# Layer 0 of a four-layer gated cross-attention kernel: other banks for the score groups, and another order of scores, products and copies

**Profiler page.** How to read it: one execution, slowest core, us unless ns; L and a number is a source line. 1 busy time by engine, 2 the same in 40 slices (tenths; PEclk the granted TensorE clock), 3 DMA queues, 4 the chain that set the end, 5 groups by cost and what they waited for, 6 DMA issues and landing times.

```text
span 371.7 us, 4854 instructions; the slowest of 8 cores (366.9 to 371.7 us)
## 1 busy us (share of the span) xinstructions
PE 331.8 (89%) x1905; PEld 190.4 (51%) x1905; DVE 149.1 (40%) x297; ACT 132.3 (36%) x296; POOL 54.3 (15%) x65
## 2 busy tenths in 40 slices
PE   6799997976898778999899999988999898999996
PEld 2588864652354534534345445434875465444452
DVE  0468514556354191231777676203240037302110
ACT  2616434364333665203786514410123123221020
POOL 0616005065004000001543000000000000000000
PEclk9899997595799995999999999999999999999999
DMA  6999960008979590317666235433000594443800
GB/s 125 339 302 269 350 228 2 2 3 241 323 214 322 183 287 12 115 61 278 227 231 232 103 115 198 170 127 128 0 3 0 180 313 187 124 181 92 274 22 29
DMA packets 11703, 61.23 MB, mean 165 GB/s; under 512 B 1312, under 2 KB 2080, under 8 KB 6432
## 3 DMA queue, kind: packets, MB, share of 16 engines
q1 hardware_dynamic: 11680, 60.92, 50.3%
HBM read 60.65 MB, written 0.26 MB: 164 GB/s over the span
## 4 chain that ended last, share of the span: by engine, by line
PE 70%; DVE 14%; ACT 7%; issue 4%; DMA 2%; POOL 2%; SPq 0%; DVEq 0%; ACTq 0%
PE psum L331 45%; PE psum L413 7%; ACT area_a L947 6%; PE psum L352 4%; PE psum L671 2%; DMA area_b<-ctx_dram 2%; PE psum L429 2%; DVE area_a L1368 2%; PE psum L714 1%; DVE area_b L1379 1%; DVE area_a L1450 1%; POOL area_a L937 1%; DVE area_a L1448 1%; PE psum L494 1%; PE psum L402 1%
## 5 line engine op out<-in xcount | busy, mean ns | idle before, releaser
L947 ACT ACTIVATE area_a<-psum 128x128 f32<-128x128 f32 (+8 forms) x127 | 50.6, 422 | 148.0 <-PE psum L331 61.3
L331 PE MATMUL psum<-ring,area_a 128*128 128x512 f32 (+2 forms) x102 | 47.9, 614 | 3.3 <-ACT area_a L947 3.3
L331 PE MATMUL psum<-ring,xT 128*128 128x512 f32 (+2 forms) x100 | 41.1, 556 | 1.1 <-ACT xT L947 1.1
L879 POOL TENSOR_TENSOR ln_rstd<-ln_ve,minus_half 128x1 f32<-128x1 f32 (+1 forms) x11 | 7.0, 632 | 203.9 <-DVE ln_ve L1276 203.9
L413 PE MATMUL psum<-area_ar 128*128 128x512 f32 x96 | 32.2, 465 | 0.0
L331 PEld LDWEIGHTS psum<-ring,area_a 128*128 128x128 f32 (+1 forms) x102 | 19.1, 196 | 25.2 <-issue 24.5
L331 PE MATMUL psum<-area_ar 128*128 128x512 f32 x96 | 24.5, 414 | 4.9 <-DVE area_ar L1300 4.9
L331 PE MATMUL psum<-area_a,xT 128*128 128x512 f32 (+3 forms) x68 | 26.0, 524 | 2.8 <-ACT area_a L947 1.6
L331 PEld LDWEIGHTS psum<-ring,xT 128*128 128x128 f32 x100 | 18.3, 190 | 18.0 <-issue 12.6
L331 PE MATMUL psum<-ring,ctx_own 128*128 128x512 f32 (+2 forms) x56 | 26.3, 606 | 0.9 <-DVE area_b L1379 0.9
L352 PE MATMUL psum<-consts 128*128 128x512 f32 x58 | 26.7, 597 | 0.0
(11 more groups left out here) (162 smaller groups left out, 431.5 us busy)
## 6 DMA issues: line engine op xcount, KB each, us to landing
ring<-stream_dram SPq DMA_DIRECT2D x25, 1024.0 KB, 6.1
area_a<-stream_dram SPq DMA_DIRECT2D x10, 1024.0 KB, 6.5
area_b<-f_dram SPq DMA_DIRECT2D x6, 1024.0 KB, 14.7
ring<-stream_dram SPq DMA_DIRECT2D x5, 768.0 KB, 4.2
area_b<-ctx_dram SPq DMA_DIRECT2D x4, 512.0 KB, 9.8
area_a<-stream_dram SPq DMA_DIRECT2D x2, 768.0 KB, 4.1
area_b<-f_dram SPq DMA_DIRECT2D x2, 704.0 KB, 11.2
area_b<-l0w_dram SPq DMA_DIRECT2D x4, 256.0 KB, 9.1
```

Of the source, the lines that this page charges most:

```text
L331: mm = nc.tensor.matmul(dst, lhs, rhs, start=first and n == 0, stop=last and n == len(terms) - 1)
L879: nc.gpsimd.tensor_tensor(ln_rstd[:, at:at + n], ln_ve[:, at:at + n], minus_half[:, 0:n], ALU.pow).then_inc(rstd_ready, 1)
L947: return nc.scalar.activation(dst, src, function, **kw)
```

**Starting point.**

| | before |
|---|---|
| time, median (lowest to highest) | 372.9 us (372.87 to 384.71) |
| profiled execution: time, span of the slowest core | 373.46 us, 371.7 us |
| busy: PE, PEld, DVE, ACT, POOL | 89%, 51%, 40%, 36%, 15% |
| chain that ended last: PE, DVE, ACT, issue | 70%, 14%, 7%, 4% |
| PEclk, slices 5 to 11 of 40 (46.5 to 111.5 us) | 9, 5, 7, 9, 5, 7, 9 tenths |
| DMA busy tenths, the same slices | 9, 0, 0, 0, 8, 9, 7 |

**Computes.**

```python
def _L0_xattn_ref(q, v, k, Wq, bq, Wk, bk, Wv, bv, head_num):   # 16 heads of 32
    def proj(x, W, bias):
        y = x @ W.T + bias
        return y.reshape(b, s, head_num, hd).transpose(0, 2, 1, 3).reshape(b * head_num, s, hd)
    Q, K, V = proj(q, Wq, bq), proj(k, Wk, bk), proj(v, Wv, bv)
    scores = jnp.einsum('bqd,bkd->bqk', Q, K) / jnp.sqrt(jnp.asarray(hd, jnp.float32))
    attn = jax.nn.softmax(scores, axis=0)
    res = jnp.einsum('bqk,bkd->bqd', attn, V)
    return res.reshape(b, head_num, s, hd).transpose(0, 2, 3, 1).reshape(b, s, hd * head_num)

x = x + jnp.tanh(g_xattn[0]) * _L0_xattn_ref(_layernorm(x, axis=-1), ctx, ctx, L0_Wq, L0_bq, L0_Wk, L0_bk, L0_Wv, L0_bv, 16)
# then the feed-forward of layer 0, and three more layers
```

**Change tried.** Score group 1 takes the turn banks for its heads 0 and 1, and group 2 takes them for its heads 2 and 3, so that groups 0 to 2 go round six banks. In groups 0 to 2 TensorE does the first four score tiles in one run, then four products (KC is 4), then the other four tiles, and then the eight products that are left. On ScalarE the query copies of the next group go ahead of a group's exponentials, the first copy of group 3 goes ahead of the exponentials of group 2, the Abs pass of a group stands in its own place behind the first copy (for group 3 behind the exponentials of group 2), and the copy of the values goes behind the last exponentials.

```diff
         def l0_score_ring(ht, r):
 
-            return ((quad,) * 4, (quad,) * 4, (turn, turn, quad, quad), (quad, quad, gemm, gemm))[ht][r]
+            return ((quad,) * 4, (turn, turn, quad, quad), (quad, quad, turn, turn), (quad, quad, gemm, gemm))[ht][r]
...
-            def scores_among(scores, queries, tiles):
-
-                for _ in range(T // tiles):
-                    steps(queries, 1)
-                    steps(scores, tiles)
+            def scores_around(scores, queries, n):
+
+                steps(scores, T // 2)
+                steps(queries, n)
+                steps(scores)
                 steps(queries)
-                steps(scores)
...
             steps(l0_queries(1, 0))
             steps(l0_queries(0, 1))
-            scores_among(l0_scores(0), l0_queries(1, 1), 1)
+            scores_around(l0_scores(0), l0_queries(1, 1), KC)
             steps(l0_queries(2, 0))
-            scores_among(l0_scores(1), l0_queries(2, 1), 1)
+            scores_around(l0_scores(1), l0_queries(2, 1), KC)
             steps(l0_queries(3, 0))
-            last_queries = l0_queries(3, 1)
-            steps(last_queries, 3)
-            scores_among(l0_scores(2), last_queries, 2)
+            scores_around(l0_scores(2), l0_queries(3, 1), KC)
             steps(l0_scores(3))
...
                 l0_score_ring(ht, 3).filled(act, ("l0s", ht, 3))
-                f2_abs(f"l0s{ht}")
...
             l0_first(0)
+            f2_abs("l0s0")
             l0_queries(1, 1)
+            l0_queries(2, 0)
             l0_exps(0)
-            l0_queries(2, 0)
             l0_first(1)
+            f2_abs("l0s1")
             l0_queries(2, 1)
+            l0_queries(3, 0)
             l0_exps(1)
-            l0_queries(3, 0)
             l0_first(2)
+            f2_abs("l0s2")
             l0_queries(3, 1)
+            l0_first(3)
             l0_exps(2)
-            l0_first(3)
-            evacuate(quad, "l0v", l0_v, quad.filled(act, "l0v"))
+            f2_abs("l0s3")
             act.wait_ge(l0_below_ready, 1)
             copy(l0_f[:, :, :], l0_f[:, :, :], ACT.Exp, scale=L0_HD ** -0.5).then_inc(l0_f_ready, 1)
             l0_last_exps()
+            evacuate(quad, "l0v", l0_v, quad.filled(act, "l0v"))
```

**Predicted.** TensorE, fed through a loop with VectorE and ScalarE, was taken to bound the kernel around the change. Savings of 11 us up to group 2 and later waits sum to 14.5 us, less 1.5 us: 360.0 us, range 356.0 to 366.5.

**Outcome.** Faster: a run takes 3.0% less time than it did.

The changed kernel takes 361.8 us (361.40 and 362.14) against 372.9 us: a ratio of 0.9703, 95% interval 0.9675 to 0.9731, so 11.1 us less. Some executions of every kernel here have a die at a lower clock and are left out of all comparisons; the kernel without half of group 0's scores showed no other kind and is judged by its trace alone.

What follows compares the result with a forecast made beforehand.

Steps and rivals of the forecast that it cites:

- Group 0 in 2.9 us, group 1 at 56.4 us, group 2 8.4 us behind it: Layer 0 scores on TensorE: fewer switches, start after two shifts and full clock save 11 us up to group 2.
- The rest of the wait ahead of group 3 stays: TensorE ahead of score group 3: the 2.09 us wait stays in part, its query copy still behind an Abs pass.
- The last copy ahead of the exponentials saves VectorE's wait of 2.02 us: Last first copy on ScalarE, moved ahead of the exponentials: VectorE's 2.02 us wait goes.
- The value copy behind the exponentials saves the sum's wait of 1.55 us: Value copy on ScalarE, moved behind the last exponentials: the sum's 1.55 us wait for ScalarE goes.
- 1.5 us given back, because a longer wait for the last maximum leaves the value product at half clock: Value product on TensorE: a longer wait for the last maximum keeps it at half clock, 1.5 us off the gain.
- The weight stream moves along: Weight stream, released by the last scores: moves along by about 11 us, its later gaps assumed to cover the rest.
- The strongest objection: Small score matmul bursts drop the clock from group 0, layer 0 at half rate, weights late: about 381 us; slower 0.03.

**Why the prediction was right, and what was mis-sized.**

The forecast was 360.0 us in a range of 356.0 to 366.5, faster by over 2%; measured were 361.8 us.

**Main cause.** TensorE's new order of scores and products in layer 0. Put alone into the kernel before it gave about 8.3 of the 11.1 us (364.5 and 364.8 us against 372.3 to 373.7 on the same chip); taken alone out of the changed kernel it cost nearly 6 us (366.8 to 367.9), so the parts do not simply add up. It works in two ways. A group's scores are ready after 2.9 us instead of 5.5, because two switches between scores and products took the place of fourteen, and four products the place of seven. And with less waiting the clock of TensorE stays at 2.4 GHz: before, all eight cores waited 2.6 to 2.7 us ahead of score group 1 and then ran at half clock for 10 to 14 us; after, they wait 0.7 to 0.8 us and all run that stretch at full clock. The clock's share is shown by itself: filling that wait with ten products whose results are not used, and changing nothing else, took the kernel before to 368.4 us, against 371.0 to 373.4 on the same chip (ratio 0.9893, 0.9837 to 0.9949).

The Trainium skill, "TensorE: Matmul & The Clock Gate", Part 1, says that the throttled clock is the default and that activity releases it. The trace agrees: 0.50 behind the wait, 1.00 when the wait was filled with unused products.

Point by point:

- *Group 0 in 2.9 us, group 1 at 56.4 us, group 2 8.4 us behind it.* Measured 2.91 us, 55.90 us and 8.42 us on the slowest core. These steps, which made 11 of the forecast 14.5 us, held: up to group 2 the slowest cores differ by 11.1 us and the medians by 10.4. The forecast's working of the 8.4 us does not add up, though: it names sixteen products behind the 2.9 us, which at its 0.25 us would give 6.9. There are twenty, which makes 7.9; the rest is two short waits, 0.29 and 0.19 us on the slowest core. That the 8.4 was met is in part luck.
- *The rest of the wait ahead of group 3 stays.* It is 1.38 us (2.09 before), behind the query copy, as said.
- *The last copy ahead of the exponentials saves VectorE's wait of 2.02 us.* This step failed. The wait is still 1.5 to 2.0 us, because the scores of group 3 themselves come late. TensorE stopped twice in the middle of a run of scores, 1.07 us in group 2 and 2.20 us in group 3, put down to issue. The stops were on all eight cores, at the same two instructions, 256 instructions apart (126 matmuls, their weight loads and four waits for semaphores), and each ended 1.2 to 1.5 us after a 16 KiB packet of the instruction queue: TensorE had run out of instructions, and the forecast had no such term. With 32 score matmuls (64 in the trace) left out of group 0, ahead of them, the packets came in time, both stops were gone on all cores, and VectorE's wait was gone too (0.03 us).
- *The value copy behind the exponentials saves the sum's wait of 1.55 us.* It did: the wait is gone, and with ScalarE's old order put back it returned as 1.55 us, with the sum 2.0 us later. In the time of that kernel (360.6 to 363.5 us) no loss is resolved, because its cores took some 2 us less behind layer 0.
- *1.5 us given back, because a longer wait for the last maximum leaves the value product at half clock.* It did not come this way. That wait became shorter (0.8 to 1.6 us against 2.5 to 3.9), since the pauses had made TensorE late; on half of the cores the swap and value product still ran partly or wholly at half clock (4.6 to 5.7 us, against 2.9 on the others), but they had done so on seven of eight cores before. What was lost in place of this term are the pauses: the medians' gain fell from 10.4 us at group 2 to 6.8 at the end of group 3. Without the pauses the wait was 4.1 us and the clock fell over it, so that removing 3.3 us of pauses brought the sum forward by only 0.8 us beyond the work left out. Here lost time and the clock's fall replace each other.
- *The weight stream moves along.* The stretch behind layer 0 grew by 0.7 us between the slowest cores, within what the cores of one execution differ by. Behind layer 0 no wait of TensorE on the slowest core is put down to a weight transfer.

The forecast of 13 us net thus came out at 11.1: right in its largest step, and near in the total partly by luck, since the pauses, which it lacked, came in the place of the 1.5 us that it gave back. The strongest objection, that small score matmuls in one run would let the clock fall, did not happen in groups 0 to 2: 1.00 on all cores. In group 3 the clock fell on all of them, over or just behind the pause.

Not settled: the worth of the six-bank rings. With the old rings the time was 360.4 to 365.1 us (ratio 0.9738, 0.965 to 0.983), which covers no effect and 3 us; group 1 started 1.2 us later, and on two of eight cores the clock fell over the longer wait. Nor was it shown why the packets of instructions come late at just these places.

**What to carry to other kernels.**

Read a fully busy TensorE together with its granted clock: some 12 us in which TensorE looked fully busy at half clock hid about 4 us, and the lever lay in the 2.6 us of waiting ahead of it. When small matmuls feed another engine's chain, give them in few long runs and put just enough other work between; group 0 became 2.6 us shorter with three products and twelve switches fewer, which at 0.25 us a product makes an estimate of 0.15 us a switch, and more by what followed. After a gain, look at once for what the saved time turns into: here part of it came back as pauses for want of instructions, and without these as a longer wait with the clock falling behind it.

**What the runs showed of the hardware beyond that.**

- Long runs of small matmuls can outrun the instruction supply. The pauses were 0.5 to 1.1 us in group 2 and 1.9 to 2.5 us in group 3 on most cores, in steps of about 0.27 us. A fall of the clock in group 1 changes them: with the old rings one core held up in this way showed none and another 3.3 us in group 3, and with TensorE's new order alone one core showed none. In the five kernels that have such pauses, all 71 at the three places ended 1.1 to 1.5 us after a packet of the instruction queue. The Trainium skill, "Runtime: NRT & Kernel Launch", "Instruction fetch mechanics", says that instructions are fetched in blocks of 16 KiB, or 256 instructions, by a DMA queue of the sequencer's own. The trace agrees in spacing (256 recorded instructions) and in size (15 packets with 0.25 MB on the queue). That page calls the cost mostly hidden; here 3.3 us were not hidden on TensorE.
- The length of a wait alone does not decide whether the clock falls. Ahead of group 1, behind 2.6 us it fell on eight of eight cores; behind 1.9 to 2.0 us on two of eight in one kernel and on five of eight in another; behind 1.4 to 1.5 us on six of eight, where scores and products had been in turn before it; behind 0.8 us on none.
